# Five groups of four bf16 matmuls whose result nobody reads, put into TensorE's order of steps in a fused four-layer kernel on one Trainium2 core

## The chip, the cores and the metric

The kernel runs on one core of a Trainium2 chip. The metric is the device time of one execution in microseconds (us), as the median of several runs; lower is better. The engines are named as in the profile: PE is TensorE (matmuls; PEld is its loading of weights), DVE is VectorE, ACT is ScalarE, POOL is GpSimd, and SP is SyncE, which issues the DMAs.

## The reference, cut to what matters

Sixteen sequences x[b] of 256 tokens by 256 channels pass through four layers in turn, each with its own weights, and partly steered by a condition vector per sequence:

```python
for b in range(16):
    # layer 0: rank-8 products made from the condition, exact gelu between
    x1 = ((gelu((x @ a1) @ bb1.T)) @ a2) @ bb2.T + x
    # layer 1: graph attention over the first 20 nodes, 16 heads, two directions
    sf = x1 @ W_self + q_part
    x2 = x1 + relu(sf + gat(sf, adj, 0) + gat(sf, adj, 1))
    # layer 2: attention over 256 tokens, 16 heads of 16 channels, then an MLP 256-1024-256
    x3 = x2 + g_msa * (softmax(q @ k.T) @ v @ Wo + bo)
    x4 = x3 + g_mlp * (gelu(modulate(ln(x3)) @ W1) @ W2 + b2)
    # layer 3: linear attention, softmax over channels of q and over tokens of k
    out = x4 + gate * (silu(modulate(ln(softmax(q) @ (softmax(k).T @ v)))) @ out_W + b)
```

All data is fp32. In the scores of layer 2 the fp32 q and k are split into three bf16 parts each, which are stacked on 96 rows, so that these products run in bf16 (98 rows with the two rows of maxima).

## The kernel before

The work is a software pipeline written out by hand. Each sequence is one "item", and three items are in flight: F (with G) does layers 0 and 1 and the q and k of layer 2 of the newest item, A does the attention and the MLP of the item before it, and L does layer 3 of the one before that. N issues loads for the next item. `ORDER` gives each engine one list of steps, such as `A:m3`; `phase` walks this list once for each set of items in flight, and skips the steps of a part that has no item. There are 16 passes in which A has an item; 14 of them have F, A and L all in flight. Each engine runs its own list strictly in order, and waits on semaphores (`wait_ge`) for what another engine has to finish; no step overtakes another on its engine.

Names that the change and the prediction use, in PE's order:

- `F:low1`, `F:low2`, `F:low3`, `F:low4`: the low-rank chain of layer 0. `low3` is 128x32 columns in four parts into the PSUM bank pair FB, `low4` waits until DVE has copied its result to `y1` (L1148) and expands it again.
- `A:v`: the values of the attention into PSUM bank VB; DVE adds the bias and writes `vp` (L1301).
- `L:n2`, `L:n2b`: the transposes before and after the layer norm of layer 3. `n2b` (L587, `LB<-ident,xn_l`) waits for DVE's `xn_l` (L1265).
- `F:sum` (`FB<-x_,mean_w`), `F:self` (`FB<-x_,W`), `L:lq` (`LB<-W,xm_l`), `F:gq0` (`FB<-graph,W`, 256 columns), `F:gk` (the same tiles, 20 columns), `F:gq1`.
- `A:m0` to `A:m7`: the attention's scores, four bf16 matmuls of 256 columns each, into `SS[:, u % 2]`; DVE takes the row maxima of each (`mx_`, L1307). `m<u>` waits for the maxima of `m<u-2>`, `m0` and `m4` wait for the DMAs that fill the first and the second half of `stack`. `A:x0` and `A:x1` transpose the maxima into VB (L782); `x0` waits for the maxima of `m3`. DVE makes the negative maxima (`nmx`), and SP sends them to two rows of `stack` (L451).
- `A:e0` to `A:e7`: the scores again with the maxima taken off (`SS<-stack`, 98 rows), each read by ACT's exponential (`probs`, L1003); `A:p0` to `A:p3` are the products with the values.

SP issues 20 gathers `stack<-scr` (L427) for each item, ten for either half of the heads. DVE's steps around here are `L:lq` (L1342, L1345, L1347), `F:gq0` (L1193), then `A:m0` to `A:m4` and `A:x0`, `A:m5` to `A:m7`, and later `F:s0` (L1224 and on).

The kernel before has groups of such matmuls already, as steps `K:b_...`. They write to `SS[:, 1]` and multiply the identity, read as bf16. A K step runs only in passes where A has no item, at the start and at the end:

```python
            bits = ident[:, :].bitcast(BF16)

            def busy(name):
                def step(it, s):
                    for _ in range(BUSY.get(name, 0)):
                        mm(SS[:, 1, 0:2 * P], bits[:, 0:P], bits)
                return step
```

Of the kernel before, what the change touches and what calls it, by code (L numbers as in the profile page):

```python
# [13 lines left out]
P = 128  # L14
# [6 lines left out]
M = 20  # L21
# [15 lines left out]

ORDER = {
    "PE": '''
        F:low1 A:v K:b_low2 F:low2 K:b_n2 L:n2 K:b_low3 F:low3 K:b_low4 F:low4 K:b_n2b L:n2b F:sum K:b_self F:self K:b_lq L:lq  # L40
        K:b_gq0 F:gq0 M:mod A:m0 A:m1 F:gk M:modT A:m2 A:m3 A:m4 A:x0 A:m5 A:m6 F:gq1 A:m7 K:b_lk L:lk A:x1
        A:e0 A:e1 K:b_gv F:gv A:e2 A:e3 A:p0 A:e4 A:e5 A:p1 K:b_s0 F:s0 A:e6 A:e7 K:b_lv L:lv A:p2 A:p3 K:b_lkt L:lkt A:ot
        K:b_s1 F:s1 A:yt K:b_lqt L:lqt A:wo K:b_t0 F:t0 A:n1 K:b_lc L:lc K:b_t1 F:t1 K:b_ly L:ly A:n1b K:b_pv F:pv A:h0 A:h1 K:b_n3b
        L:n3b K:b_n0 F:n0 A:h2 A:h3 K:b_lo L:lo K:b_n0b F:n0b A:w2a K:b_q F:q F:k A:w2b
    '''.split(),
    "DVE": '''
        A:cq A:rk F:low1 A:v A:ck L:n2 F:low3 L:n2b F:low4 F:sum F:self L:lq F:gq0 A:m0 A:m1 A:m2 A:m3 A:m4 A:x0 A:m5
# [102 lines left out]
def build(nc, x_in, cond_in, adj_in, w_in, v_in, r_in, s_in, low_in, out):  # L150
    ctx = ExitStack()
    with ctx:
        def sb(name, shape, dt=F32):
            return ctx.enter_context(nc.sbuf_tensor(name, shape, dt))
# [4 lines left out]
        def progress(name, names):  # L159
            return Progress(sem(name), names.split())  # L160
# [32 lines left out]
        x1 = sb("x1_", [P, C, T])  # L193
# [8 lines left out]
        gq1 = zq  # L202
# [18 lines left out]
        vp = sb("vp", [P, TT, H, 2 * DH])  # L221
# [20 lines left out]
        ly = sb("ly", [P, TT, D])  # L242
# [26 lines left out]
        VB = ctx.enter_context(nc.psum_tensor("VB", [P, 512], F32))  # L269
# [22 lines left out]
        e1 = sb("e1", [P, 2 * C, B])  # L292
# [44 lines left out]
        dve_att = progress("dve_att", "cq rk vp ck m0 m1 m2 m3 m4 hi0 lo0 m5 m6 m7 hi1 lo1 ri yq x3")  # L337
# [18 lines left out]
        def each(name, stage, n):  # L356
            return {f"{name}{i}": (lambda it, s, i=i: stage(it, s, i)) for i in range(n)}
# [198 lines left out]
        def _(pe):  # L556
# [3 lines left out]
            def mm(out_, lhsT, rhs, start=True, stop=True):  # L560
                return pe.matmul(out_, lhsT, rhs, start=start, stop=stop)  # L561
# [81 lines left out]
            bits = ident[:, :].bitcast(BF16)  # L643
# [105 lines left out]
            def norm_back(it, s, i, bank, xn):  # L749
                pe.wait_ge(*dve_ln[i].at(s, it, "xn1"))  # L750
                to_channels(bank, xn).then_inc(*pe_ln[i].inc("back"))
# [13 lines left out]
            def att_max(it, s, u):  # L765
# [10 lines left out]
                                  stack[0:KS, 0, h, t * P:(t + 1) * P], stack[0:KS, 1, h, :])  # L776
                last.then_inc(*pe_att.inc(f"m{u}"))

            def att_turn_max(it, s, i):
                pe.wait_ge(*dve_att.at(s, it, f"m{4 * i + 3}"))  # L780
                for t in range(TT):
                    last = pe.transpose(VB[0:H // 2, i * T + t * P:i * T + (t + 1) * P],  # L782
                                        mx2[:, t, i * H // 2:(i + 1) * H // 2], ident[:, :])
                last.then_inc(*pe_att.inc(f"x{i}"))
# [96 lines left out]
            def lin_out(it, s):  # L881
# [9 lines left out]
                **each("s", gat_scores, TT), **each("t", gat_turn, TT), "pv": gat_values,  # L891
                "n0": lambda it, s: norm_in(0, FB[:, 1, :], x2, dve_gat.at(s, it, "x2")),
                "n0b": lambda it, s: norm_back(it, s, 0, FB[:, 0, :], nf.xn),
                "q": att_q, "k": att_k, "v": att_v,
                **each("m", att_max, 8), **each("x", att_turn_max, 2), **each("e", att_exp, 8), **each("p", values, 4),
                "ot": att_turn, "yt": att_back, "wo": att_out,
                "n1": lambda it, s: norm_in(1, AB[0], x3, dve_att.at(s, it, "x3")),
# [592 lines left out]
```

## Time and profile before

| what | value |
|---|---|
| time, median of 3 runs (lowest to highest) | 1324.79 us (1323.3 to 1328.89) |
| time of the profiled execution | 1323.65 us |
| its span, first to last instruction | 1321.9 us |
| PE busy | 1181.8 us, 89% of the span, 7734 matmuls |
| PEld busy | 908.6 us, 69% |
| DVE busy | 869.5 us, 66% |
| ACT busy | 550.4 us, 42% |
| POOL busy | 112.9 us, 9% |
| mean granted clock of PE | 0.946 of full |

Busy time is the time in which an engine has at least one instruction at work. The granted clock is 1.00 at 2.4 GHz and 0.50 at 1.2 GHz; between these a figure is a mean over a stretch. A fp32 matmul of the program shows as two records, so "x8" of a fp32 product of 256 columns is four matmuls of the program; transposes and bf16 matmuls show as one each. In a line of the timeline, "[0.75 <-DVE y_ L1148]" is how long the engine stood idle before the first instruction of the line, and what released it.

### The profile page before, as it was taken

The page shows a single profiled execution, that of the slowest core. Times are in us where ns is not written, and L with a number is a line of the kernel's source. Part 1 is how long each engine was busy: PE and PEld are TensorE (multiplying, and loading weights), DVE is VectorE, ACT ScalarE, POOL GpSimd, SP SyncE. Part 2 cuts the span into 40 slices and gives each one's busy share as a digit, 9 for nine tenths or more (in the row PEclk, how much of TensorE's full clock was granted, in tenths as well). Part 3 has the DMA queues.
Part 4 walks back from the last instruction along what each step waited for, and adds up shares of the span by engine and source line. Part 5 has one row for each costly group of instructions (what it writes and reads, how often), then busy time and mean ns, then how long its engine had stood idle before and what let it go on. Part 6 is the DMA issues. An engine that isn't in the chain of part 4 may idle for free.

```text
span 1321.9 us, 19510 instructions
## 1 busy us (share of the span) xinstructions
PE 1181.8 (89%) x7734; PEld 908.6 (69%) x7734; DVE 869.5 (66%) x1744; ACT 550.4 (42%) x916; POOL 112.9 (9%) x213
## 2 busy tenths in 40 slices
PE   6777889899899989899999989999998989988878
PEld 2555767677676867677676767767686767767566
DVE  2537486785958577684958678594858678594432
ACT  1132436154453526254353516345353615445342
POOL 1010102010100201010010201010010201010000
PEclk9988989899999989999998989999998989999798
DMA  9403030404011030403013030402113040301100
GB/s 378 198 22 74 9 73 1 96 7 94 9 57 47 16 87 1 94 10 85 18 40 64 1 102 1 94 10 72 32 30 73 1 96 7 94 2 43 38 9 8
DMA packets 49071, 72.46 MB, mean 55 GB/s; under 512 B 8258, under 2 KB 37586, under 8 KB 48082
## 3 DMA queue, kind: packets, MB, share of 16 engines
q1 hardware_dynamic: 48980, 71.21, 20.5%
q8 instruction: 61, 1.00, 0.3%
q14 instruction: 30, 0.25, 0.1%
HBM read 54.12 MB, written 16.79 MB: 54 GB/s over the span
## 4 chain that ended last, share of the span: by engine, by line
PE 63%; DVE 22%; ACT 6%; POOL 3%; issue 2%; DMA 2%; SPq 1%; DVEq 0%; POOLq 0%; ACTq 0%
PE SS L561 18%; PE FB L561 17%; PE VB L561 13%; PE LB L561 8%; DVE mx_ L1307 5%; DVE x_ L1270 2%; DMA W<-in_low 2%; POOL PR L547 2%; PE LB L587 2%; PE FB L731 1%; ACT L1047 1%; ACT probs L1003 1%; DVE xn_l L1265 1%; PE SS L587 1%; DVE S L1227 1%
## 5 line engine op out<-in xcount | busy, mean ns | idle before, releaser
L1003 ACT ACTIVATE probs<-SS 128x1024 f32<-128x1024 f32 x128 | 124.5, 1029 | 206.4 <-PE SS L561 206.4
L561 PE MATMUL SS<-stack 98*128 98x256 bf16 (+1 forms) x1024 | 160.1, 296 | 28.9 <-DVE mx_ L1307 19.3
L1307 DVE TENSOR_REDUCE mx_<-SS 128x4 f32<-128x1024 f32 x128 | 149.0, 1212 | 14.5 <-PE SS L561 14.5
L561 PEld LDWEIGHTS SS<-stack 98*128 98x128 bf16 (+1 forms) x1024 | 97.6, 104 | 80.9 <-ACT probs L1003 20.4
L561 PE MATMUL SS<-xm_a,W 128*128 128x256 f32 x512 | 117.4, 382 | 1.1 <-ACT xm_a L966 1.1
L561 PE MATMUL VB<-big_a,W 128*128 128x256 f32 x512 | 115.6, 379 | 0.0
L561 PEld LDWEIGHTS SS<-xm_a,W 128*128 128x128 f32 x512 | 94.7, 190 | 18.7 <-issue 5.8
L561 PEld LDWEIGHTS VB<-big_a,W 128*128 128x128 f32 x512 | 96.1, 190 | 12.4
L547 POOL TENSOR_TENSOR PR<-PR,ri_f 128x640 f32<-128x640 f32 x32 | 40.6, 1271 | 736.9 <-DVE ri_f L1238 735.8
L561 PE MATMUL FB<-graph,W 128*128 128x256 f32 (+1 forms) x512 | 98.8, 339 | 1.0 <-DVE graph L1184 1.0
L1279 DVE TENSOR_SCALAR big_f<-FB,V 128x256 f32<-128x256 f32 x64 | 27.9, 478 | 104.0 <-PE FB L561 104.0
L561 PEld LDWEIGHTS FB<-graph,W 128*128 128x128 f32 x512 | 84.9, 207 | 11.1 <-DVE graph L1184 1.4
L561 PE MATMUL VB<-probs,vp 128*32 128x256 f32 x1024 | 65.4, 384 | 0.5 <-ACT probs L1003 0.5
L561 PE MATMUL LB<-W,xm_l 128*128 128x256 f32 x256 | 62.6, 388 | 1.6 <-ACT xm_l L966 1.1
L561 PE MATMUL FB<-xm_f,W 128*128 128x256 f32 x256 | 58.6, 382 | 0.4 <-ACT xm_f L966 0.4
L731 PE MATMUL FB<-ident,PR 128*128 128x128 f32 x256 | 35.5, 284 | 23.7 <-POOL PR L547 23.7
L1025 ACT ACTIVATE q<-q 128x512 f32<-128x512 f32 x16 | 10.1, 630 | 110.6 <-DVE q L1347 110.6
L1019 ACT ACTIVATE big_a<-SS,V 128x256 f32<-128x256 f32 x128 | 50.2, 479 | 10.4 <-PE SS L561 10.2
L561 PEld LDWEIGHTS FB<-xm_f,W 128*128 128x128 f32 x256 | 49.0, 192 | 7.6 <-issue 0.9
L561 PEld LDWEIGHTS LB<-W,xm_l 128*128 128x128 f32 x256 | 48.3, 194 | 8.5 <-ACT xm_l L966 1.3
L948 ACT ACTIVATE PR<-S 128x640 f32<-128x640 f32 x32 | 23.6, 739 | 63.8 <-DVE S L1231 63.8
L731 PEld LDWEIGHTS FB<-ident,PR 128*128 128x128 f32 x256 | 30.1, 146 | 28.5 <-POOL PR L547 26.9
(224 smaller groups left out, 2159.1 us busy)
## 6 DMA issues: line engine op xcount, KB each, us to landing
stack<-scr SPq DMA_DIRECT2D x256, 64.0 KB, 3.2
scr<-part SPq DMA_DIRECT2D x96, 128.0 KB, 1.9
stack<-scr SPq DMA_DIRECT2D x64, 128.0 KB, 3.2
graph<-in_adj SPq DMA_DIRECT2D x16, 440.0 KB, 3.6
W<-in_low SPq DMA_DIRECT2D x2, 2048.0 KB, 19.8
x<-in_x SPq DMA_DIRECT2D x16, 256.0 KB, 2.8
W<-in_w SPq DMA_DIRECT2D x1, 4096.0 KB, 16.2
out_x<-lout SPq DMA_DIRECT2D x16, 256.0 KB, 2.2
```

The source lines that it names most:

```text
L547: pool.tensor_tensor(PR[:, t, :, 0:M], PR[:, t, :, 0:M], ri_f[:, t, :].unsqueeze(2).to_broadcast([P, 2 * H, M]), ALU.mult)\
L561: return pe.matmul(out_, lhsT, rhs, start=start, stop=stop)
L587: last = pe.transpose(bank[:, c * T + t * P:c * T + (t + 1) * P], src[:, t, c * P:(c + 1) * P], ident[:, :])
L731: last = pe.transpose(FB[:, g // 4, g % 4 * P:(g % 4 + 1) * P], PR[:, t, 4 * g:4 * g + 4, :].rearrange("p h m -> p (h m)"), ident[:, :])
L948: act.activation(PR[:, t, :, 0:M], S[:, t, :, :], ACT.Exp).then_inc(*act_gat.inc(f"e{t}"))
L1003: act.activation(probs[:, u % 4, :, :].rearrange("p a t -> p (a t)"), SS[:, u % 2, :], ACT.Exp)\
L1019: last = act.activation(hid[:, m, :], AB[(i + 2) % 4][:, k * T:(k + 1) * T], ACT.Gelu, bias=vec("mb1")[:, m:m + 1])
L1047: "exp": lambda it, s: act.preload_act_table_set("natural_log_exp_and_others"),
L1227: dve.tensor_tensor(scores, scores, heads(bias), ALU.add).then_inc(*dve_gat.inc(f"a{t}"))
L1270: last = dve.scalar_tensor_tensor(out=dst[:, c, :], in0=bank[:, c * T:(c + 1) * T], scalar=gate[:, c:c + 1], in1=base[:, c, :], op0=ALU.mu ...
L1279: last = dve.tensor_scalar(qk[:, k, c, :], FB[:, k, c * T:(c + 1) * T], vec(b)[:, c:c + 1], 1.0 / DH if k == 0 else 1.0, ALU.add, ALU.mult)
L1307: dve.tensor_reduce(mx2[:, :, 2 * u:2 * u + 2].rearrange("p t k -> p k t"), SS[:, u % 2, :].rearrange("p (k t n) -> p k t n", k=2, t=TT), ...
```

## The change

A new step `att_busy` issues four bf16 matmuls of 128 rows and columns by 256 columns, identity by identity, into PSUM bank VB, columns 0 to 255. It first waits for DVE's `vp`, the last reader of VB before. No one reads what it writes; the next writer of these columns is `A:x0`, which starts anew. It stands in PE's order five times as A:d0 to A:d4: before `F:low4`, before `L:n2b`, after `A:m2`, after `A:m3`, and after `A:m4`. So it runs in all 16 passes in which A has an item, and never in the others. The other engines' orders, and all other steps, are as before.

```diff
-        F:low1 A:v K:b_low2 F:low2 K:b_n2 L:n2 K:b_low3 F:low3 K:b_low4 F:low4 K:b_n2b L:n2b F:sum K:b_self F:self K:b_lq L:lq
-        K:b_gq0 F:gq0 M:mod A:m0 A:m1 F:gk M:modT A:m2 A:m3 A:m4 A:x0 A:m5 A:m6 F:gq1 A:m7 K:b_lk L:lk A:x1
+        F:low1 A:v K:b_low2 F:low2 K:b_n2 L:n2 K:b_low3 F:low3 K:b_low4 A:d0 F:low4 K:b_n2b A:d1 L:n2b F:sum K:b_self
+        F:self K:b_lq L:lq K:b_gq0 F:gq0 M:mod A:m0 A:m1 F:gk M:modT A:m2 A:d2 A:m3 A:d3 A:m4 A:d4 A:x0 A:m5 A:m6
+        F:gq1 A:m7 K:b_lk L:lk A:x1 A:e0 A:e1 K:b_gv F:gv A:e2 A:e3 A:p0 A:e4 A:e5 A:p1 K:b_s0 F:s0 A:e6 A:e7 K:b_lv
...
+            def att_busy(it, s):
+
+                pe.wait_ge(*dve_att.at(s, it, "vp"))
+                for _ in range(4):
+                    mm(VB[:, 0:2 * P], bits[:, 0:P], bits)
+
...
-                "q": att_q, "k": att_k, "v": att_v,
+                "q": att_q, "k": att_k, "v": att_v, **{f"d{i}": att_busy for i in range(5)},
```

## Rows read from the trace of the kernel before

**Rows 1.** The page's first two sections: busy time, and the granted clock in 40 slices.
```profile
PE 1181.8 (89%) x7734; PEld 908.6 (69%) x7734; DVE 869.5 (66%) x1744; ACT 550.4 (42%) x916; POOL 112.9 (9%) x213
...
PEclk9988989899999989999998989999998989999798
```
**Rows 2.** Windows of one period each (start:end, length, busy by engine, clock, DMA, GB/s).
```profile
170.00:245.10 75.10, 69.46 (x458) 54.27 (x458) 53.70 (x108) 33.32 (x56) 6.66 (x12) 0.95 0.19 46
...
1146.30:1221.40 75.10, 66.81 (x433) 53.26 (x434) 52.60 (x105) 32.72 (x55) 7.98 (x10) 0.95 0.16 38
```
**Rows 3.** Windows within one period, cut where the granted clock changes.
```profile
617.82:621.23 3.41, 1.79 (x16) 0.88 (x16) 2.89 (x10) 1.81 (x4) 0.00 (x0) 1.00 0.73 193
621.23:624.65 3.42, 3.42 (x10) 2.62 (x9) 0.97 (x3) 1.02 (x2) 0.00 (x0) 0.50 0.83 159
...
631.48:634.89 3.41, 2.04 (x16) 1.16 (x15) 3.41 (x4) 0.00 (x0) 0.00 (x0) 1.00 0.00 0
634.89:638.30 3.41, 3.20 (x13) 2.40 (x14) 3.38 (x6) 0.00 (x0) 0.00 (x0) 0.50 0.00 1
```
**Rows 4.** Timeline of PE in the same period (start, us, what, idle before).
```profile
619.29 0.70 PE L561 MATMUL FB<-y_,upT 64*128 64x256 f32 x4 [0.75 <-DVE y_ L1148]
620.78 0.73 PE L587 MATMUL LB<-ident,xn_l 128*128 128x128 f32 x4 [0.78 <-DVE xn_l L1265]
...
629.12 1.04 PE L561 MATMUL SS<-stack 96*128 96x256 bf16 x8
...
632.84 0.61 PE L561 MATMUL SS<-stack 96*128 96x256 bf16 x4 [0.52 <-DVE mx_ L1307]
634.06 0.60 PE L561 MATMUL SS<-stack 96*128 96x256 bf16 x4 [0.61 <-DVE mx_ L1307]
635.10 0.59 PE L782 MATMUL VB<-ident,mx_ 128*8 128x128 f32 x2 [0.44 <-DVE mx_ L1307]
635.48 1.91 PE L561 MATMUL SS<-stack 96*128 96x256 bf16 x8
...
663.75 1.09 PE L731 MATMUL FB<-ident,PR 128*128 128x128 f32 x8 [0.91 <-POOL PR L547]
```
**Rows 5.** The chain that ended last, in order of time, same period (start, us, what).
```profile
621.51 4.32 PE FB L561 x12
625.83 1.74 PE LB L561 x8
...
630.52 4.54 DVE mx_ L1307 x4
...
635.69 1.71 PE SS L561 x8
637.40 2.23 PE FB L561 x8
```
**Rows 6.** Timeline of DVE, same period.
```profile
630.44 5.74 DVE L1307 TENSOR_REDUCE mx_<-SS 128x4 f32<-128x1024 f32 x5
...
640.11 1.23 DVE L1307 TENSOR_REDUCE mx_<-SS 128x4 f32<-128x1024 f32 x1 [0.91 <-PE SS L561]
...
649.40 0.82 DVE L1224 TENSOR_TENSOR S<-FB,mask 128x640 f32<-128x640 f32 x1 [0.18 <-PE FB L561]
```
**Rows 7.** Timeline of SP's queue, same period: issue of DMAs.
```profile
618.90 9.22 SPq L427 DMA_DIRECT2D stack<-scr  x20
636.97 1.32 SPq L451 DMA_DIRECT2D stack<-nmx  x2
```
**Rows 8.** DMA issues by line: KB each, us from issue to landing.
```profile
stack<-scr SPq DMA_DIRECT2D x16, 64.0 KB, 3.3
```
**Rows 9.** Windows at lowered clock in the first and the last pass with A, and one of the last pass with L.
```profile
109.20:116.05 6.85, 5.59 (x25) 3.41 (x23) 5.78 (x8) 0.00 (x0) 0.00 (x0) 0.50 0.07 11
...
1232.22:1242.46 10.24, 8.99 (x33) 5.71 (x34) 7.49 (x10) 0.00 (x0) 0.00 (x0) 0.50 0.01 2
...
1303.90:1307.30 3.40, 3.40 (x33) 3.23 (x31) 0.61 (x2) 0.90 (x1) 0.00 (x0) 1.00 0.03 5
```

More of the change, by code:

```diff
@@ L39 @@
     "PE": '''
-        F:low1 A:v K:b_low2 F:low2 K:b_n2 L:n2 K:b_low3 F:low3 K:b_low4 F:low4 K:b_n2b L:n2b F:sum K:b_self F:self K:b_lq L:lq
-        K:b_gq0 F:gq0 M:mod A:m0 A:m1 F:gk M:modT A:m2 A:m3 A:m4 A:x0 A:m5 A:m6 F:gq1 A:m7 K:b_lk L:lk A:x1
-        A:e0 A:e1 K:b_gv F:gv A:e2 A:e3 A:p0 A:e4 A:e5 A:p1 K:b_s0 F:s0 A:e6 A:e7 K:b_lv L:lv A:p2 A:p3 K:b_lkt L:lkt A:ot
-        K:b_s1 F:s1 A:yt K:b_lqt L:lqt A:wo K:b_t0 F:t0 A:n1 K:b_lc L:lc K:b_t1 F:t1 K:b_ly L:ly A:n1b K:b_pv F:pv A:h0 A:h1 K:b_n3b
-        L:n3b K:b_n0 F:n0 A:h2 A:h3 K:b_lo L:lo K:b_n0b F:n0b A:w2a K:b_q F:q F:k A:w2b
+        F:low1 A:v K:b_low2 F:low2 K:b_n2 L:n2 K:b_low3 F:low3 K:b_low4 A:d0 F:low4 K:b_n2b A:d1 L:n2b F:sum K:b_self
+        F:self K:b_lq L:lq K:b_gq0 F:gq0 M:mod A:m0 A:m1 F:gk M:modT A:m2 A:d2 A:m3 A:d3 A:m4 A:d4 A:x0 A:m5 A:m6
+        F:gq1 A:m7 K:b_lk L:lk A:x1 A:e0 A:e1 K:b_gv F:gv A:e2 A:e3 A:p0 A:e4 A:e5 A:p1 K:b_s0 F:s0 A:e6 A:e7 K:b_lv
+        L:lv A:p2 A:p3 K:b_lkt L:lkt A:ot K:b_s1 F:s1 A:yt K:b_lqt L:lqt A:wo K:b_t0 F:t0 A:n1 K:b_lc L:lc K:b_t1 F:t1
+        K:b_ly L:ly A:n1b K:b_pv F:pv A:h0 A:h1 K:b_n3b L:n3b K:b_n0 F:n0 A:h2 A:h3 K:b_lo L:lo K:b_n0b F:n0b A:w2a
+        K:b_q F:q F:k A:w2b
     '''.split(),
```

## The prediction

> **What bounds the kernel now.** I read the page first, to see which engine is full: PE is busy 89% of the span, DVE 66% [rows 1]. The clock row there is the second thing to see: 8s stand among the 9s all along, so PE does not run at full clock all the time. Then I cut the steady part into equal windows: from 170.0 to 1221.4 there are 14 of 75.10 us, each with a mean clock of 0.95 [rows 2], of which the first and the last are shown. A mean of 0.95 over 75.1 us is 0.05 x 2 x 75.1 = 7.5 us at half clock, within rounding two stretches of 3.4 us. Smaller windows find them at the same two places of each period: 621.23 to 624.65 and 634.89 to 638.30 in the one that I show, at 0.50, which is 1.2 GHz instead of 2.4 [rows 3]. The durations bear it out: m5 and m6 take 1.91 us for eight bf16 matmuls, m0 and m1 at full clock 1.04 [rows 4].
>
> What PE did before each fall is what the change touches. In the 3.41 us before the first, it was busy 1.79 us: short steps, with 0.75 us idle before low4 and 0.78 before n2b. In the 3.41 us before the second, 2.04 us: m2, m3, m4 with 0.52, 0.61 and 0.44 idle between them [rows 3, 4]. No other stretch of the period has such a run of waits; the next largest single wait is 0.91 us, for POOL, alone between dense steps, and the clock stays up there [rows 4].
>
> Last I read the chain that ended last, since a slow stretch costs only what lies on it. In the first slow stretch the chain is PE itself: sum and self, 4.32 us, then lq, 1.74. Then it is DVE (its maxima, 4.54), and in the second slow stretch PE again: x0, then m5 and m6 1.71, gq1 2.23 [rows 5].
>
> **What the groups cost.** No row of the steady part has these operands; the nearest are the scores, bf16 and 256 columns too. Eight show 1.04 us and four 0.61 [rows 4], so (1.04 - 0.61) / 4 = 0.108 each, and a group takes 0.43 us of issue. They all go into waits that another engine ends: d0 0.43 into 0.75, d1 into 0.78, d2 into 0.52, d3 into 0.61, d4 into 0.44 [rows 4]. The waits in the rows are counted from the end of the last matmul's tail, so each has some room more. I take 0. The cover is DVE's y1, xn_l and maxima; where it is too thin, the full 0.61 with its tail counts: 0.09 for d2 and 0.17 for d4, 0.26 a period, 4 us in all 16 passes. That is the upper bound. Their own wait, for vp, holds nothing up: DVE writes vp before y1, in its own order, and low4 waits for y1. If the clock is low when they run, a group takes twice its 0.43, or 0.86 (m5 and m6 show 1.91 where m0 and m1 show 1.04), and no longer fits; that is a rival below.
>
> **What the first fall gives back if it goes.** PE is busy all of 3.42 us at half clock, 1.71 us of work at full. Saved: 1.71. What is late next? lq, DVE's steps on q, gq0 and the sequence of maxima follow in a chain and all move up by 1.71. m0 moves from 629.12 to 627.4 and needs ten of the 20 gathers: they are issued from 618.90 at 9.22 / 20 = 0.46 each, the tenth at 623.05, and land 3.3 later, at 626.4 [rows 4, 7, 8]. m4 moves from 634.06 to 632.35 and needs the last, issued at 627.7, landed at 631.0. Both fit, by 1.0 and 1.3 us. So the gathers leave the 1.71 whole; they would cap it at about 2.7.
>
> **What the second fall gives back.** PE's x0, m5, m6 and gq1. m6 needs the maxima of m4, which DVE ends at 630.44 + 5.74 = 636.18 [rows 6]; m6 at full clock then ends its issue at 636.65 instead of gq1 starting at 637.40, a gain of 0.75, and gq1 falls from 2.23 to 8 x 0.216 = 1.73 (lq's eight records on the chain show 1.74), a gain of 0.5 [rows 5]. So PE reaches e0 1.2 us sooner. But DVE has idled 0.91 before the maxima of m7, and can gain no more than that; its next short wait is 0.18, before S of s0 at 649.40 [rows 6]. From there the chain is DVE's. So the end of this stretch moves by 0.91 + 0.18 = 1.09 at most, if PE's 1.2 comes through. e0 must also find the negative maxima landed: they are issued at 636.97, and e0 comes after m7's maxima, which end at 641.34 and by this sum at 640.43, 3.5 us after the issue [rows 6, 7]; how long that DMA takes no row shows, and the gathers' 3.3 would just fit [rows 8]. I take 1.0, with 0.7 and 1.2 as bounds.
>
> **The sum.** A period: 1.71 + 1.0 - 0 = 2.7 us, and 14 periods give 38. The two ends: in the first pass with A, 6.85 us are at half clock, PE busy 5.59 [rows 9]; part of it goes by in waits for gathers, so I take 1.0 (bounds 0 and 2.8, half of the busy time). In the last pass with A, 10.24 us are at half clock from 1232.22 with 8.99 of PE busy [rows 9]. There d2 to d4 may run at half clock and cost up to 0.4 each, or may shorten the slow stretch, up to 4.5; I take 0. Total: 38 + 1 = 39. Against the profiled execution's own 1323.65 us (1.75 more than its span) that is 1284.6. The median of the runs lies 1.1 above it, so 1285.7; I say **1285.5**.
>
> **Whether the clock stays up** is the choice on which all this hangs. For it: the same kind of matmul in the last pass fills its stretch (3.40 of 3.40 busy) at clock 1.00 [rows 9], so the groups are at work as far as the profile can see. d0 and d1 raise the busy time before the first fall from 1.79 to about 2.65, and d2 to d4 that before the second from 2.04 to about 3.3 [rows 3, 4]. Against it: some of the busy time ahead of the second fall is gk's, products of 20 columns, which may weigh little, and as the period shrinks the places where the clock is decided wander through the period, so some passes may still lose one stretch.
>
> The Trainium skill speaks against the change in one point. "TensorE: Matmul & The Clock Gate", section "HAM oscillation", puts the fall down to long unbroken idle gaps between bursts of matmuls. This trace does not agree: the clock falls twice a period with no unbroken idle time above 0.91 us [rows 4]. By the page's rule alone these short waits would not be the cause, filling them would change nothing, and the time would stay at 1325; that is the second rival.
>
> **The rivals.**
> - *One fall goes, the other stays.* The second is the likelier to stay, since gk's small products and the scores on 96 rows are still around d2 to d4. Then 14 x 1.71 = 24 us: 1301. If it stays in some periods only, between 1285 and 1301. For it: PE's load around gk. Against: three groups, more than the first fall gets. If only the second goes, 14: 1311.
> - *The groups do nothing to the clock.* They then cost 0 to 4 us, hidden in the waits: 1325 to 1329. For it: the page's rule. Against: rows 3 and 4, where the falls follow the two runs of short waits and nothing else.
> - *Slower.* The groups don't keep the clock up, and the second fall comes one stretch sooner, before d2. Then d2, d3 and d4 run at half clock, 0.86 us each into waits of 0.52, 0.61 and 0.44 [rows 4], so that the steps behind them are late by 0.34 + 0.25 + 0.42 = 1.01; m3, m4 and x0 feed DVE's maxima, which are the chain [rows 5]. In 16 passes that is 16 us: 1341. It decides once falls that go give back less than 1.0 a period. For it: these groups lie right ahead of a fall today. Against: today the clock is full until 634.89, after all three [rows 3].
>
> **How the numbers follow.** Chances: both falls go 0.62; one stays in some or all periods 0.22; nothing 0.10; slower 0.06. About half a per cent (6.6 us) is what a measurement of this kernel can tell from no change. Every time of the first two cases is faster by more than that (even 1311), nearly all of the third is within it, the fourth is beyond: faster 0.85, same 0.10, slower 0.05. The first case's own range is 14 x (1.71 + 0.7) = 34 with 4 of cost, so 30, to 14 x 2.9 + 2.8 + 4.5 = 48: 1277 to 1295. The last few of these need all bounds at once, so the range begins at 1279; it reaches up to 1303 to take in one fall that stays.
>
> **What the new profile would show.** The period in steady state 72.4 us instead of 75.10, with mean clock 1.00; sum and self 2.6 us instead of 4.32; m5 and m6 not at 1.9; the idle before low4, n2b, m3, m4 and x0 down to 0.1 to 0.3, while these steps start no later after DVE's release; m0 not released by a DMA; DVE's wait of 0.91 before m7's maxima near 0. The prediction is wrong if windows at 0.50 are still there twice a period, if m0 or m4 now wait for the gathers, or if e0 waits for the negative maxima so that the second gain is lost.

## The result, and the profile after

Four runs of the changed kernel gave 1286.83 us as their median (1283.54 to 1290.57), the kernel before 1324.05 beside them. The ratio is 0.972, 95% interval 0.9694 to 0.9745: faster, by 37 us. The forecast was 1285.5 in a range of 1279 to 1303. The profile below is of the slowest of the four runs, 1290.57 us; the others had a mean clock of 0.984 to 0.987 where it had 0.979.

The page of the changed kernel, span, busy time and granted clock in 40 slices (for [rows 1]):

```profile
span 1288.8 us, 20150 instructions
...
PE 1179.6 (92%) x8054; PEld 909.0 (71%) x8054; DVE 868.6 (67%) x1744; ACT 549.9 (43%) x916; POOL 112.7 (9%) x213
...
PEclk9978999999999999999999999999999999999898
```

PE has 320 matmuls more and is busy 2 us less. The clock row has lost its 8s between the two ends. The mean granted clock of the span is 0.979, after 0.946; (1 - 0.979) x 2 x 1288.8 is 54 us at half clock, where it was (1 - 0.946) x 2 x 1321.9 = 143.

Windows of one period each, 14 of them from the first pass with all three items in flight (for [rows 2]; first and last shown):

```profile
166.63:239.06 72.43, 69.06 (x479) 53.90 (x478) 53.42 (x107) 33.30 (x56) 6.64 (x12) 1.00 0.20 46
...
1108.27:1180.70 72.43, 68.88 (x479) 53.84 (x477) 53.45 (x107) 33.29 (x56) 5.88 (x7) 1.00 0.22 39
```

All 14 are 72.43 or 72.44 long, at clock 1.00 throughout. PE's timeline in one of them (for [rows 4]; `VB<-ident` are the new groups):

```profile
606.36 0.61 PE L562 MATMUL VB<-ident 128*128 128x256 bf16 x4
607.18 0.70 PE L562 MATMUL FB<-y_,upT 64*128 64x256 f32 x4 [0.21 <-DVE y_ L1155]
607.82 0.61 PE L562 MATMUL VB<-ident 128*128 128x256 bf16 x4
608.67 0.66 PE L588 MATMUL LB<-ident,xn_l 128*128 128x128 f32 x4 [0.24 <-DVE xn_l L1272]
...
619.13 0.61 PE L562 MATMUL SS<-stack 96*128 96x256 bf16 x4
619.57 0.60 PE L562 MATMUL VB<-ident 128*128 128x256 bf16 x4
620.35 0.60 PE L562 MATMUL SS<-stack 96*128 96x256 bf16 x4 [0.17 <-DVE mx_ L1314]
620.78 0.60 PE L562 MATMUL VB<-ident 128*128 128x256 bf16 x4
621.39 0.38 PE L789 MATMUL VB<-ident,mx_ 128*8 128x128 f32 x2
621.61 0.60 PE L562 MATMUL SS<-stack 96*128 96x256 bf16 x4
```

Read the distances between starts. From m3 to m4 it is 1.22 us and from m4 to x0 1.04, and in [rows 4] it is the same 1.22 and 1.04. The groups have filled the waits and moved nothing.

The chain of the same period (for [rows 5]):

```profile
609.32 2.80 PE FB L562 x12
612.12 1.74 PE LB L562 x8
613.88 0.70 DVE q L1349
...
616.81 5.67 DVE mx_ L1314 x5
622.52 0.61 PE SS L562 x4
623.13 1.73 PE FB L562 x8
...
634.63 0.83 DVE S L1231
```

Sum and self take 2.80 us instead of 4.32, gq1 1.73 instead of 2.23, and DVE's maxima follow each other without the wait of 0.91 that stood before m7's.

### The profile page after: what moved, and what is told of

It is laid out like the page before. It is cut to its first block, busy times and chain, and to the rows that moved or that the text cites. A ratio compares the mean times of both kernels' runs of the same rounds, so it can differ in the third digit from the quotient of the medians.

```text
span 1288.8 us, 20150 instructions
## 1 busy us (share of the span) xinstructions
PE 1179.6 (92%) x8054; PEld 909.0 (71%) x8054; DVE 868.6 (67%) x1744; ACT 549.9 (43%) x916; POOL 112.7 (9%) x213
## 3 DMA queue, kind: packets, MB, share of 16 engines
q8 instruction: 63, 1.03, 0.3%
## 4 chain that ended last, share of the span: by engine, by line
PE 62%; DVE 23%; ACT 7%; POOL 3%; issue 2%; DMA 2%; SPq 1%; DVEq 0%; POOLq 0%; ACTq 0%
PE SS L562 18%; PE FB L562 15%; PE VB L562 14%; PE LB L562 8%; DVE mx_ L1314 6%; DVE x_ L1277 2%; DMA W<-in_low 2%; POOL PR L548 2%; PE FB L732 2%; PE LB L588 1%; ACT L1054 1%; ACT probs L1010 1%; DVE xn_l L1272 1%; PE SS L588 1%; DVE S L1234 1%
## 5 line engine op out<-in xcount | busy, mean ns | idle before, releaser
L562 PE MATMUL SS<-stack 98*128 98x256 bf16 (+1 forms) x1024 | 149.5, 279 | 19.7 <-DVE mx_ L1314 8.2
L562 PEld LDWEIGHTS SS<-stack 98*128 98x128 bf16 (+1 forms) x1024 | 91.8, 99 | 67.2 <-ACT probs L1010 20.5
L562 PE MATMUL FB<-graph,W 128*128 128x256 f32 (+1 forms) x512 | 90.8, 321 | 1.0 <-DVE graph L1191 1.0
L562 PEld LDWEIGHTS FB<-graph,W 128*128 128x128 f32 x512 | 77.3, 192 | 8.3 <-DVE graph L1191 1.4
L562 PE MATMUL VB<-ident 128*128 128x256 bf16 x320 | 51.0, 284 | 0.3 <-DVE vp L1308 0.3
```

## The experiments

Each kernel starts from the changed one. Ballast means matmuls whose result nobody reads, as in the groups. The first place is sum and self, which come behind the waits of low4 and n2b; the second is m5, m6 and gq1, behind the waits of m3, m4 and x0. "Falls" below are stretches at clock 0.50, which last 3.4 us, or twice that when two follow each other; the counts are those in the 14 steady periods. The kernel before has 28, two in every period. A period is read from one start of `FB<-ident,up` in PE's timeline to the next. Falls and periods are those of the one profiled run of each kernel, the median those of all its runs.

| run | what stands in the order | median (range), us | ratio to before, 95% | falls | periods, us |
|---|---|---|---|---|---|
| the change | five groups of 4 | 1286.8 (1283.5 to 1290.6) | 0.972, 0.9694 to 0.9745 | 0 | 72.43 |
| e1 | d0, d1 | 1320.4 (1307.7 to 1323.2) | 0.996, 0.9928 to 0.9993 | 24 | 73.1 to 74.6 |
| e2 | d2, d3, d4 | 1294.1 (1290.5 to 1295.4) | 0.9772, 0.9743 to 0.98 | 5 | 72.44 or 74.1 |
| e3 | the five waits without a matmul | 1325.3 (1322.5 to 1328.0) | 1.0012, 1.0 to 1.0025 | 28 | 75.1 |
| e4 | five groups on 32 x 32 of the array | 1325.8 (1324.4 to 1333.4) | 1.0026, 1.0009 to 1.0043 | 28 | 75.1 |
| e5 | five groups of 2 | 1288.6 (1284.5 to 1290.9) | 0.9734, 0.9703 to 0.9765 | 5 | 72.44 to 74.6 |
| e6 | five groups of 8 | 1285.6 (1284.5 to 1289.0) | 0.9719, 0.9685 to 0.9753 | 0 | 72.51 |
| e7 | the change and five groups where PE never waits | 1319.8 (1317.4 to 1323.4) | 0.9975, 0.9959 to 0.999 | 0 | 74.63 |
| e8 | the change and more groups in the end passes | 1283.8 (1283.5 to 1284.2) | 0.9701, 0.9676 to 0.9726 | 0 | 72.43 |
| e9 | only the five groups where PE never waits | 1346.0 (1344.2 to 1347.8) | 1.0169, 1.014 to 1.0198 | 20 | 75.6 to 77.6 |
| e10 | e6 and e8 together | 1285.9 (1284.6 to 1287.0) | 0.972, 0.9698 to 0.9742 | 1 | 72.5 to 74.6 |
| e11 | d0, d1, d3 | 1299.4 (1296.4 to 1302.4) | 0.9822, 0.9792 to 0.9852 | 10 | 72.4 to 74.8 |
| e12 | d0, d1 full, d2 to d4 on 32 x 32 | 1328.6 (1322.3 to 1336.4) | 1.0039, 1.0014 to 1.0063 | 28 | 75.0 |

**e1 and e2: each place alone.**

```diff
e1
-        ... A:m2 A:d2 A:m3 A:d3 A:m4 A:d4 A:x0
+        ... A:m2 A:m3 A:m4 A:x0
e2
-        ... A:d0 F:low4 K:b_n2b A:d1 L:n2b
+        ... F:low4 K:b_n2b L:n2b
```

> Groups d0 and d1 alone; d2 to d4 are taken out. My theory (each pair or trio of groups holds the clock at its own place): the half-clock stretch at sum and self goes, the one at m5, m6 and gq1 stays, a steady period of 75.09 - 1.7 = 73.4 us, time about 1300 us (1296 to 1304). Rival A (it takes both places, since one fall brings the other): 1320 to 1326. Rival B (the chain alone does it, d2 to d4 are idle ballast): 1287.

> Groups d2, d3 and d4 alone; d0 and d1 are taken out. My theory: the half-clock stretch at m5, m6 and gq1 goes, which gives 1.0 us a period, 14 in all: 1310 us. The other fall may then come in some periods only, as the period shifts against the instants at which the clock changes; so 1296 to 1312. Rival A: 1320 to 1326. Rival C (the second place gives more than the first, since PE and DVE take turns there): under 1300 with the first fall in every period.

e1 gave 1320, 20 us more than I expected, in the range of my rival A; its ten runs lie apart, 1307.67 to 1323.16, and the profile is of the fastest. The first place is cured in that run: no fall at sum and self, so it is not rival A's mechanism. But the second place does not stay as it was. In ten of 14 periods the clock is now low for two stretches there instead of one. PE's timeline of two periods of e1, the first with one fall, the second with two:

```profile
550.97 0.61 PE L562 MATMUL SS<-stack 96*128 96x256 bf16 x4 [0.52 <-DVE mx_ L1314]
552.19 1.00 PE L562 MATMUL SS<-stack 96*128 96x256 bf16 x4 [0.61 <-DVE mx_ L1314]
...
624.10 1.03 PE L562 MATMUL SS<-stack 96*128 96x256 bf16 x4 [0.52 <-DVE mx_ L1314]
625.32 1.01 PE L562 MATMUL SS<-stack 96*128 96x256 bf16 x4 [0.19 <-DVE mx_ L1314]
```

m3 at 0.61 is at full clock, at 1.03 at half: in the second period the clock is low already at m3, one step sooner. A fall of two stretches makes a period of 74.1 to 74.6, one of a single stretch 73.1. That accounts for the profiled run, 8 us over what I expected. For the other 13 us up to the median I have no profile: the runs of 1320 us and more had a mean clock of 0.946 to 0.950, about the 0.946 of the kernel before, where this run had 0.952. So they lost still more clock, and where they lost it is not shown.

e2 gave 1294, in its range, and by a reason that I had only as a possibility: without any ballast in the low-rank chain, the first fall comes in five periods of 14. The windows of three periods of e2 (the first is cut 0.6 us late, which changes nothing in it):

```profile
601.30:673.70 72.40, 67.94 (x474) 53.29 (x470) 53.42 (x108) 33.32 (x56) 6.66 (x12) 1.00 0.19 47
673.16:747.20 74.04, 69.58 (x472) 54.44 (x471) 53.44 (x107) 33.32 (x56) 6.66 (x12) 0.98 0.18 47
747.20:819.60 72.40, 67.94 (x471) 53.29 (x470) 53.46 (x107) 33.33 (x56) 6.66 (x12) 1.00 0.17 47
```

The work in them is the same, and so are the waits before low4 and n2b, 0.76 and 0.78. One has the fall and costs 1.6 to 1.7 more, the others don't have it. So whether a fall comes at a weak place depends also on where the place lies in time. The two groups' worths do not add: 3 us for d0 and d1 alone, 29 for d2 to d4 alone, 37 together. d0 and d1 are worth 3 or 7 to 8, depending on what stands elsewhere.

**e3: the steps without their matmuls.**

```diff
                 pe.wait_ge(*dve_att.at(s, it, "vp"))
-                for _ in range(4):
-                    mm(VB[:, 0:2 * P], bits[:, 0:P], bits)
```

> The five steps stand in the order, but with their wait for vp alone and no matmul (none of the computation changes). My theory: the gain is the matmuls' alone, so the clock falls twice a period as before and the time is 1324 us, within 4. Rival (the change in the order of instructions or of the weight loads around the waits gives something by itself): 1290 to 1315 with two falls a period.

1325.3, two falls a period. The gain is the matmuls' own.

**e4 and e12: the waits filled with little work.**

```diff
-                    mm(VB[:, 0:2 * P], bits[:, 0:P], bits)
+                    mm(VB[0:32, 0:2 * P], bits[0:32, 0:32], bits[0:32, :])
```

> The same five groups of four matmuls of 256 columns, so the same duration and the same waits filled, but on 32 rows and 32 columns of the array instead of 128 by 128 (still without a use). Theory that filling the idle time is what counts: as with full groups, 1287 us, clock 0.98 and no fall in the steady part. Theory that a matmul counts by how much of the array it drives: the falls stay, two a period, 1324 us, perhaps 1322 to 1329, PE's idle time before low4, n2b, m3, m4 and x0 down all the same. I lean to the second, 0.65 to 0.35, since the stretch before the first fall holds eight matmuls of 32 columns that show as busy.

> d0 and d1 as in the change, d2, d3 and d4 on 32 rows and 32 columns. It closes a gap of the run with all groups thin, in which the falls had moved to one place. If a thin group holds no clock, this is the run with d0 and d1 alone: one or two falls at m2 to gq1 in every period, periods of 73.1 to 74.6 us, 1305 to 1323. If filling the waits with anything holds it there: 1287.

Neither is faster than the kernel before. In e4 both falls of a period stand back to back at m3 to gq1. As the first place was free of falls there, e4 alone could not tell whether the thin groups had held it, so e12 has them at the scores only. PE's timeline of e12:

```profile
633.37 1.86 PE L562 MATMUL FB<-graph,W 128*128 128x20 f32 x16
635.08 0.61 PE L562 MATMUL SS<-stack 96*128 96x256 bf16 x4
635.62 0.61 PE L562 MATMUL VB<-ident 32*32 32x256 bf16 x4
636.21 0.81 PE L562 MATMUL SS<-stack 96*128 96x256 bf16 x4
636.96 1.03 PE L562 MATMUL VB<-ident 32*32 32x256 bf16 x4
637.92 1.03 PE L562 MATMUL SS<-stack 96*128 96x256 bf16 x4
638.88 1.03 PE L562 MATMUL VB<-ident 32*32 32x256 bf16 x4
639.85 0.59 PE L795 MATMUL VB<-ident,mx_ 128*8 128x128 f32 x2
```

The fall begins in m3, at 636.21. PE is busy without a gap there, and the timeline shows no wait since n2b at 625.75; its clock falls all the same. A group on 32 rows and 32 columns takes the same 0.61 us and does not hold the clock at the scores. Whether the rows or the columns matter, no run tells apart. For the first place the steady part of e4 leaves it open; in e4's first pass with A the clock does fall right behind the thin d0 and d1, from 99.9 on, and the four records of mean_w take 1.94 us where the change shows 1.13. I had expected e12 at 1305 to 1323, like e1; it gave 1328.6, with two falls in each period and 75.0 where e1 had 73.1 to 74.6. The groups run at half clock themselves there and stand in the way: from m3 to x0 it is 3.64 us, where the change has 2.26. That is the mechanism of my "slower" rival, brought about by groups that don't hold the clock.

**e5, e6 and e11: how many are needed, and what more cost.**

```diff
e5, e6
-                for _ in range(4):
e5 +                for _ in range(2):
e6 +                for _ in range(8):
e11
-        ... A:m2 A:d2 A:m3 A:d3 A:m4 A:d4 A:x0
+        ... A:m2 A:m3 A:d3 A:m4 A:x0
```

> All five groups, with two matmuls instead of four. If the clock follows how much of the array is driven, half the ballast is near the edge: the place at m2 to m4 should lose the clock in some periods and keep it in others, time 1290 to 1312. Rival (any work in the waits is enough): 1287. Rival (half is as good as none): 1320 to 1326. PE's idle time before low4 and n2b about 0.4 and 0.45.

> All five groups, with eight matmuls, 0.87 us each. The clock stays up in the steady part. d0 and d1 exceed the time that the changed kernel shows from their start to the next step's (0.82 and 0.85, less than 0.1 over). At m2 to m4 a group and its scores take 0.87 + 0.43 = 1.30 against DVE's 1.21 for one maximum, so PE falls behind by 0.1 at each, which the two banks of SS mostly absorb. By my theory of cover 0.2 to 0.7 us a period, 1290 to 1298. Rival (a group costs its issue wherever it stands): 20 x 0.108 = 2.2 a period more, 1320. Rival (the late x0 delays the negative maxima and with them e0): 1 us a period, 1303.

> d0, d1 and d3; d2 and d4 are taken out. One group among the scores adds 0.43 us of work to a stretch that fell with 2.04 busy. If the three groups together are needed: 1310 to 1320, as with d0 and d1 alone, one or two falls a period. If one is enough in most periods: 1287 to 1298. With two matmuls in each of three groups (0.65 us) the clock mostly stayed; I expect falls in half of the periods or more, 1300 to 1315.

Two a group is nearly enough (five falls, 1288.6, a little under my range); one group of four among the scores leaves ten falls in seven of the periods, 1299.4. Eight a group cost 0.08 us a period, 72.51 for 72.43, where the issue of 20 matmuls more would be 20 x 0.108 = 2.2. PE's timeline of e6 shows why:

```profile
617.69 0.60 PE L562 MATMUL SS<-stack 96*128 96x256 bf16 x4
618.13 1.04 PE L562 MATMUL VB<-ident 128*128 128x256 bf16 x8
619.00 0.60 PE L562 MATMUL SS<-stack 96*128 96x256 bf16 x4
619.44 1.04 PE L562 MATMUL VB<-ident 128*128 128x256 bf16 x8
620.32 0.38 PE L789 MATMUL VB<-ident,mx_ 128*8 128x128 f32 x2
```

m3 to m4 is 1.31 us instead of 1.22, so PE falls behind DVE's pace of one maximum; what it loses up to x0 it has made up by m6, which waited for DVE in the change and doesn't here. As a whole e6 is no slower than the change (I had said 1290 to 1298). In the profiled runs the end makes up for it: from the last `FB<-ident,up` on e6 takes 176.9 us, the change 180.5, but that is the change's slowest run. The medians lie 1.3 us apart and the ranges overlap, so no gain of e6 at the ends is shown.

**e7 and e9: the same groups without cover.** Five groups stand behind h0, h1, h2, h3 and lo; in e7 beside those of the change, in e9 alone.

```diff
-        ... A:h0 A:h1 ... A:h2 A:h3 K:b_lo L:lo
+        ... A:h0 A:d5 A:h1 A:d6 ... A:h2 A:d7 A:h3 A:d8 K:b_lo L:lo A:d9
```

> The five groups as in the change, and five more of four matmuls behind h0, h1, h2, h3 and lo, where PE works without a wait at full clock. They hold no clock that isn't held already, so they show the price of a group without cover: 20 x 0.108 = 2.16 us a period, period 72.43 + 2.16 = 74.6, 16 passes 35 us, 1322. Rival (the weight loads of these groups, which PE can't hide behind another's stream, cost more): 1330 to 1340. Rival (slack behind the MLP's steps hides part): 1300 to 1315.

> The kernel before with five groups of four behind h0, h1, h2, h3 and lo alone (no d0 to d4): pure ballast without cover, 2.2 us a period by the run that had ten groups. Theory that the falls of the kernel before are tied to the work and come twice in every period: 1324 + 16 x 2.2 = 1359. Theory that the first fall needs the period to lie right against the instants of the clock, and comes in every period only because 75.09 us repeats that: with the period lengthened by 2.2 it comes in some periods only, as in the run with the scores' groups alone; the fall at m5 stays in all. Then 8 or 9 of 14 falls of 1.7 us go, 1359 - 14 = 1345, at the most 1353.

PE's timeline of e7, one of these groups:

```profile
663.97 1.99 PE L562 MATMUL SS<-xm_a,W 128*128 128x256 f32 x8
665.80 0.60 PE L562 MATMUL VB<-ident 128*128 128x256 bf16 x4
666.24 1.89 PE L562 MATMUL SS<-xm_a,W 128*128 128x256 f32 x8
```

The next step starts 0.44 after the group. Five make 2.20 a period, and the period went from 72.43 to 74.63. That is the price of a group with nothing to hide it.

e9 has that price and no ballast at the weak places. It came to 1346, where the price alone, 16 x 2.2 on top of 1324, gives 1359, and the second theory 1345. That this theory hit the time so closely is partly luck: it had 8 or 9 of the first falls go and no change at the second place. Windows of e9, one period each:

```profile
165.94:243.49 77.55, 72.08 (x480) 55.90 (x479) 53.54 (x107) 33.42 (x56) 6.66 (x12) 0.96 0.18 43
243.49:320.70 77.21, 71.75 (x479) 55.68 (x478) 53.55 (x107) 33.42 (x56) 6.65 (x12) 0.96 0.17 45
320.70:396.82 76.12, 70.35 (x480) 54.82 (x478) 53.54 (x107) 33.42 (x56) 6.66 (x12) 0.98 0.18 45
```

Of its 20 falls only one is at sum and self. The second place falls in all 14 periods, five times for two stretches. In the kernel before, the first fall came in all 14, at periods that repeated to 0.02 us in nearly all. The kernel before gave 1322.3 beside e9, so the ballast cost 24 us, and 11 of its 35 came back: with a period longer by 2.2 the first place is met by a fall in one period only. By e2's 1.6 each, the 13 falls that are gone would be 21 us; the second place, where falls of two stretches make periods of 77.1 to 77.4 instead of 75.6 to 76.1, took part of it back. The ballast itself did not hold the clock at the first place: the last group before it ends more than 16 us ahead of low4, and in a period of e9 without that fall PE still waits 0.76 us before low4 and 0.78 before n2b.

**e8 and e10: the end passes.** In the first pass with A the clock is low from 110.4 to 117.2 in the changed kernel too, and there d2, d3 and d4 stand in the way:

```profile
111.71 1.06 PE L562 MATMUL VB<-ident 128*128 128x256 bf16 x4
112.56 1.06 PE L562 MATMUL SS<-stack 96*128 96x256 bf16 x4
113.41 1.06 PE L562 MATMUL VB<-ident 128*128 128x256 bf16 x4
114.27 1.06 PE L562 MATMUL SS<-stack 96*128 96x256 bf16 x4
```

e8 puts more work ahead of them, and into the waits of the last such pass:

```diff
+                n = 4 if i < 5 else 0
+                if (it, s) == (0, 0):
+                    n = {5: 8, 7: 8}.get(i, n)
+                if (it, s) == (PAIRS - 1, 1):
+                    n = {1: 24, 5: 8, 6: 8}.get(i, n)
...
-        F:self K:b_lq L:lq K:b_gq0 F:gq0 M:mod A:m0 A:m1 F:gk M:modT A:m2
+        F:self K:b_lq A:d5 L:lq K:b_gq0 F:gq0 M:mod A:d7 A:m0 A:m1 F:gk M:modT A:d6 A:m2
```

> The change, with more groups in the first and the last pass in which A has an item: in the first, eight matmuls before gq0 and eight before m0; in the last, 24 instead of four before n2b, eight before lq, eight before m2. The steady part stays as it is (72.43 a period). If the falls of these two passes (6.8 us and 13.7 us at half clock in the changed kernel) come from too little work just ahead, most of them go, and lq, m2 to m7 and the groups themselves run at full clock: 3 to 7 us less, 1280 to 1284. Rival (these passes are bound by DMA and DVE, or the new groups run at half clock themselves and are in the way): 1287 to 1292.

> The extra groups of the first and last pass, with eight matmuls instead of four in the five groups of the steady part. The steady part is about 72.5 a period as with eight before, the two end passes keep the clock a little better: 1282 (1280 to 1285). Rival (the price of eight adds up with the extra groups): 1286 to 1289.

e8 gave 1283.8, its four runs within 0.7 us. In its profile the first pass takes 69.4 us instead of 72.2, and from the last `FB<-ident,up` to the end it is 177.7 instead of 180.5; both passes keep the clock for longer. That this is the doing of the extra groups is not shown: without any of them, the profiled runs of e2 and e6 took 69.4 us for the first pass too, and e6, with eight in each of its five groups, took 176.9 at the end. In the last one the gathers then take part of it back, in e8's timeline of PE:

```profile
1184.58 1.04 PE L562 MATMUL VB<-ident 128*128 128x256 bf16 x8
1185.85 1.99 PE L562 MATMUL LB<-W,xm_l 128*128 128x256 f32 x8 [0.24 <-ACT xm_l L979]
1190.06 1.05 PE L562 MATMUL SS<-stack 96*128 96x256 bf16 x8 [2.22 <-DMA stack<-scr]
```

lq is down to 1.99 from 3.78, and m0 waits 2.22 for the gathers. e10 adds nothing to e8: 1285.9, next to my rival's 1286 to 1289 and not to my 1282. By the intervals e8, e6, e10 and the change can't be told apart; e8 has the lowest median and the narrowest runs, and that it is faster than the change is likely, not shown.

## Why the prediction was right, and where it was not

**That the clock would stay up**: right. The steady part has no fall (e3: without the matmuls it has all 28).

**What the groups cost**: 0 predicted, 0 measured. The distances from `FB<-ident,up` to n2b (7.43 before, 7.44 after) and from m2 to x0 (3.39 and 3.39) did not change, and even eight a group cost 0.08 a period. 0.43 a group of issue was right as the price without cover (0.44 in e7). This holds for the steady part; the end passes are below.

**The first fall**: 1.71 predicted, 1.60 on the chain of the changed kernel: from n2b's start to DVE's q it takes 5.21 instead of 6.81. The step took all of the 3.42 us for work that halves. On the chain, sum and self fell by 1.52 only and n2b by 0.07; that the rest is the fixed tail of a matmul I only argue.

**The second fall**: 1.0 predicted with 1.09 as the most, 1.06 measured: from m0's maxima to S of s0, 17.90 instead of 18.96. The reason given holds as well: DVE's wait of 0.91 before m7's maxima is gone, its 0.18 before S too, and no more could be had, since the chain is DVE's from there on. e0 did not wait for the negative maxima. The period came to 72.43, against 72.4 predicted. The prediction's upper bound for this fall, 1.2, is above the 1.09 that it had worked out as the most; nothing hung on it.

**The gathers**: they were to leave m4 1.3 us of room, which was too much. SP's queue issued the 20 of the period shown in 10.57 us instead of 9.22, and in three periods of 14 m4 waited for them, 0.17 to 0.44 us. SP's timeline, and PE's in another period:

```profile
606.78 10.57 SPq L428 DMA_DIRECT2D stack<-scr  x20
```

```profile
982.60 0.61 PE L562 MATMUL SS<-stack 96*128 96x256 bf16 x4 [0.26 <-DMA stack<-scr]
```

The prediction had named waits of m4 for the gathers as a sign of being wrong, and this part of it was. The periods stayed at 72.43 or 72.44 all the same, since DVE had a maximum at hand meanwhile. By these waits, a shorter period than this one would probably meet the gathers next; no run has one.

**The end passes**: wrong in part. 1.0 us of gain was put down for the first pass with A; its profiled run took 72.16 us instead of 69.72, a loss of 2.4. From m2 to x0 it is 5.08 us there instead of 3.57, since d2 to d4 run at half clock, which I had seen as possible for the last pass only; and at 144.5 the clock falls where it did not before. What this second fall costs, the same product shows, in the kernel before and in the change:

```profile
142.84 2.00 PE L561 MATMUL FB<-big_f,vbd 128*64 128x256 f32 x16 [0.35 <-ACT big_f L954]
145.11 3.34 PE L562 MATMUL FB<-big_f,vbd 128*64 128x256 f32 x16 [0.23 <-ACT big_f L961]
```

That is 1.3 of the 2.4, at a place without a group, and the rest, 1.1, is there before it. Nor does every run pay it: with groups in this pass as well, the profiled run of e5 took 69.0 us for it, and that of e6 69.4. In the last pass d2 to d4 run at half clock too (1.06 us for each group), and it came out near the 0 that was taken. The profiled run's 1290.57 is 6.0 over the sum for it, 1284.6: 3.4 in the first pass with A (+2.4 for -1.0), 1.2 in the start, before any group runs, 1.0 in the 14 periods (37.0 for 38) and 0.3 after them. The median of the runs is closer than this run.

**That one fall could stay, at 1301**: this rival was priced wrongly, by the step that takes the falls for separate amounts, each tied to its place in the work. e1 is this case, and gave 1320: with the first fall cured, the second doubled in ten of 14 periods of its fastest run, and the slower runs lost more. e2 is its mirror, priced at 1311, and gave 1294: with the second cured, the first came in only five. The sum over both was right since both went to zero.

**That the groups do nothing**: fell. The rule of the Trainium skill, "TensorE: Matmul & The Clock Gate", section "HAM oscillation", looks to unbroken idle gaps. In e12 the clock falls with no gap at all in front, which that rule does not foresee; what long gaps do to the clock, no run here shows.

**Slower, through groups at half clock**: did not happen in the steady part of the change. It did in the first and in the last pass with A of the profiled run, and in e12.

What stays open: what exactly decides, at a weak place, whether the clock falls in this period. That it is not the work alone is shown (e2, e9); a law is not.

## What to carry to other kernels

Look at the granted clock of the stretch before believing a busy engine: here two stretches of 3.4 us a period at half clock cost 2.7 us of 75, with no idle gap above 0.91 us. Ballast on the full array held the clock, and among the scores ballast of the same duration on a sixteenth of it did not. In waits that another engine ends it cost nothing; the same group behind a step that doesn't wait costs its whole 0.44 us. Don't add up falls one by one: both places fell in every period, and curing the first alone gave 3 us, the second alone 29, both 37. Try each alone and both together, and look at the new profile each time. In passes where the clock is low when they run, the groups take 1.06 us instead of 0.61; leaving them out there was not tried, and more ballast ahead of them (e8) was not shown to be faster.

## What was not expected of the hardware

A matmul's duration in the profile says nothing of what it does for the clock: four bf16 matmuls of 256 columns take 0.61 us on 32 x 32 as on 128 x 128 of the array; with the first as ballast among the scores the clock falls in every period (1328.6 us), with the second in none (1286.8).

The clock can repeat with a program's period. The kernel before ran 12 periods of 75.06 to 75.10 us with two falls each; 2.2 us of useless work added to each took the first fall out of 13 of 14 periods, though it stands more than 16 us ahead of that place and the waits there were the same. In all, 16 times 2.2 us cost 24 us and not 35, even with the second fall doubled in five periods.
